# A linear-attention block in split float16: biases in four column groups, and y of the last batch turned by TensorE

### What does this kernel compute?

```python
xn = _ln(x, ln_w, ln_b)
q = xn @ Wq + bq
k = xn @ Wk + bk + (1.0 - src_mask) * -1000000.0
q = softmax(q.reshape(b, t, h, dh), axis=-1)
k = softmax(k.reshape(b, t, h, dh), axis=1)
v = ((xn @ Wv + bv) * src_mask).reshape(b, t, h, dh)
att = einsum('bnhd,bnhl->bhdl', k, v)
y = einsum('bnhd,bhdl->bnhl', q, att).reshape(b, t, d)
emb_out = (silu(emb) @ W_emb + b_emb)[:, None, :]
scale, shift = split(emb_out, 2, axis=2)
hh = _ln(y, ln2_w, ln2_b) * (1.0 + scale) + shift
out = x + silu(hh) @ W_out + b_out
```

### What was edited?

Four things. (1) The bias products of `ln_b` with the weights run as four 32-column groups of TensorE, one feature block in each; a copy by ScalarE and one product with `quarters` (one row of ones per group) add the groups up and spread them. (2) In the last batch y is normalised by VectorE, turned by TensorE in float32, and modulated in the turned layout with one scale and one bias per partition, by ScalarE for even tiles and VectorE for odd ones; tanh, silu and the split then write `hT` itself. (3) The low parts of Wk are made by GpSimd from a scaled copy, no longer by VectorE; the scalars behind the value scale are fewer. (4) Order: attention product ahead of the output product in the last batch, one block of the third batch's k ahead of the last y product of the second, and other orders of the first batch and its neighbours on all engines.

```diff
 PE, start
-            def bk_columns(columns):
-                for f in columns:
-                    for b in range(NF):
-                        pe.wait_ge(wk_loaded[b], 16)
-                        last = nc.tensor.matmul(BK_BANK[:, f:f + 1], wk_raw[:, b, f * P:(f + 1) * P],
-                                                par[:, ROW["ln_b"] + b:ROW["ln_b"] + b + 1], start=(b == 0), stop=(b == NF - 1))
-            def bias_row(dst, m, raw, done):
-                pe.wait_ge(w_loaded[m], 16)
-                product(dst, [(lnb_wide[:, b, :], raw[:, b, :]) for b in range(NF)]).then_inc(done, 1)
+            def bias_part(m, raw):
+                for b in range(NF):
+                    pe.wait_ge(wk_loaded[b] if m == "k" else w_loaded[m], 16)
+                    lanes = slice(b * P // NF, (b + 1) * P // NF)
+                    last = nc.tensor.matmul(PART_BANK[m][lanes, :], lnb_cols[:, b, :], raw[:, b, :], start=True, stop=True,
+                                            tile_position=(0, b * P // NF))
+                last.then_inc(part_done[m], 1)
+            def bk_columns():
+                pe.wait_ge(part_ready["k"], 1)
+                for f in range(NF):
+                    last = nc.tensor.matmul(BK_BANK[:, f:f + 1], PART_ROWS["k"][:, f * P:(f + 1) * P], quarters[:, 0:1], start=True, stop=True)
+            def bias_row(dst, m, done):
+                pe.wait_ge(part_ready[m], 1)
+                nc.tensor.matmul(dst, quarters[:], PART_ROWS[m], start=True, stop=True).then_inc(done, 1)
...
 ACT, start
+            def bias_part(m):
+                act.wait_ge(part_done[m], 1)
...
+                nc.scalar.activation(PART_ROWS[m], PART_BANK[m][:], ACT.Copy).then_inc(part_ready[m], 1)
...
 DVE, start
-            weight_low("k", wk_raw, wk_hi, wk_lo, (0, 1))
-            weight_low("k", wk_raw, wk_hi, wk_lo, (2, 3))
...
 POOL, start
             def first_body():
+                weight_low("k", wk_raw, wk_hi, wk_lo, wlo_ready)
                 weight_low("v", wv_scaled, wv_hi, wv_lo, wvqlo_ready)
...
 PE, steady and last batch
+                attention_products(i)
                 if i < B - 1:
-                    attention_products(i)
                     for t in range(NT):
                         out_product(i - 1, t, LOW)
                 else:
                     out_product(i - 1, 0, LOW)
-                    attention_products(i)
                 pe.wait_ge(attlo_ready, 2 * (i + 1))
                 for t in range(NT):
-                    if i == B - 1 and t == NT - 1:
+                    if i == B - 1 and t == 2:
                         out_product(i - 1, 1, LOW)
+                    elif i == B - 1 and t == NT - 1:
+                        out_product(i - 1, 2, LOW)
+                        last_turn(0)
+                    elif i == 1 and t == NT - 1:
+                        k_products(2, (0,))
                     y_product(i, t)
                 if i == B - 1:
-                    pe.wait_ge(mod_ready, NT * i + 1)
-                    out_product(i - 1, 2, LOW)
-                    pe.wait_ge(hlo_ready, NT * i + 1)
+                    last_turn(1)
                     out_product(i - 1, 3, LOW)
+                    last_turn(2)
...
-            pe.wait_ge(y_ready, NT * B)
             for t in range(NT):
-                out_product(B - 1, t, HIGH)
+                pe.wait_ge(res_ready, NT * (B - 2) + t + 1)
+                out_product(B - 1, t, LOW)
+                if t == 0:
+                    last_turn(3)
...
+            def last_turn(t):
+                pe.wait_ge(lastnorm_ready, t + 1)
+                for b in range(NF):
+                    last = nc.tensor.transpose(HIGH[t][:, b * P:(b + 1) * P], yhat[:, t, b * P:(b + 1) * P], ident[:])
+                last.then_inc(lastturn_done, 1)
...
 ACT, steady and last batch
-                for t in range(3):
+                for t in range(NT):
                     q_exp_high(i, t)
                 if i + 1 < B:
                     att_high(i)
-                    q_exp_high(i, 3)
...
+            def last_modulation(t):
+                act.wait_ge(modcol_ready, 1)
+                act.wait_ge(lastturn_done, t + 1)
+                for b in range(NF):
+                    nc.scalar.activation(yhat[:, t, b * P:(b + 1) * P], HIGH[t][:, b * P:(b + 1) * P], ACT.Identity,
+                                         scale=mod_cols[:, 0, b:b + 1], bias=mod_cols[:, 1, b:b + 1]).then_inc(lastmod_ready, 1)
...
+            def last_h_high(t):
...
+                nc.scalar.activation(hT[:, t, HI].rearrange("p b s -> p (b s)"), h[:, t, :], ACT.Copy).then_inc(hhi_ready, 1)
...
 DVE, steady and last batch
                     result(i - 1, 0, LOW)
+                    q_total(i, 3)
                     attention_low(i)
                     result(i - 1, 1, LOW)
-                    q_total(i, 3)
                     q_inverse(i)
...
                 else:
+                    attention_out(i)
+                    last_attention_high()
+                    attention_low(i)
                     q_total(i, 2)
-                    result(i - 1, 0, LOW)
-                    attention_out(i)
                     q_total(i, 3)
-                    attention_low(i)
                     q_inverse(i)
...
+            def normalised(t):
+                dve.wait_ge(yrstd_ready, last + t + 1)
+                nc.vector.tensor_scalar(yhat[:, t, :], yhat[:, t, :], y_mv[:, t, 0:1], y_rstd[:, t:t + 1], ALU.subtract,
+                                        ALU.mult).then_inc(lastnorm_ready, 1)
+            def odd_modulation(t):
+                dve.wait_ge(lastturn_done, t + 1)
+                for b in range(NF):
+                    nc.vector.tensor_scalar(yhat[:, t, b * P:(b + 1) * P], HIGH[t][:, b * P:(b + 1) * P], mod_cols[:, 0, b:b + 1],
+                                            mod_cols[:, 1, b:b + 1], ALU.mult, ALU.add).then_inc(lastodd_ready, 1)
```

More of the change, by code:

```diff
@@ L145, in attention_kernel @@
         w_v_top, mask_top_all, mod_top_all = top_all["v"][:, 0:1], top_all["k"][:, 1:2], top_all["mod"]
-        bv_top, v_bound, v_pow, v_inv, v_scale, v_scale2, v_eps, v_unscale = (scalar_column() for _ in range(8))
+        bv_top, v_bound, v_pow, v_inv, v_eps, v_unscale = (scalar_column() for _ in range(6))
         penalty, minus_penalty = scalar_column(), scalar_column()
@@ L177, in attention_kernel @@
         bk_done, bq_done, bv_done = sem("bk_done"), sem("bq_done"), sem("bv_done")
+        part_done = {m: sem(f"b{m}_part_done") for m in "kvq"}
+        part_ready = {m: sem(f"b{m}_part_ready") for m in "kvq"}
         bvrow_taken = sem("bvrow_taken")
@@ L301, in turn_h @@
                     sync.wait_ge(out_done, NT * (j - 1) + t + 1)
[L302 to L305, removed]
+                sync.wait_ge(hlo_ready, NT * j + t + 1)
                 turn(hT, h_split, t, h_turned[t])
@@ L317, in body @@
                     load_x(i + 2)
-                if i and i + 1 < B:
+                if i > 1 and i + 1 < B:
                     for t in range(NT):
@@ L348, in _ @@
                 body(i)
-            for t in range(NT):
-                turn_h(B - 1, t)
             store(B - 2)
@@ L407, in _ @@
             rstd_of_x0(0)
+            nc.gpsimd.memset(quarters[:], 0.0).then_inc(quarters_clear, 1)
+            pool.wait_ge(quarters_clear, 1)
+            for b in range(NF):
+                nc.gpsimd.memset(quarters[b * P // NF:b * P // NF + 1, :], 1.0).then_inc(quarters_ready, 1)
+                pool.wait_ge(quarters_ready, b + 1)
             rstd_of_x0(1)
+            nc.gpsimd.memset(att_hi[:], 0.0).then_inc(zero_ready, 1)
+            nc.gpsimd.memset(att_lo[:], 0.0).then_inc(zero_ready, 1)
             def h_low(j, t):
@@ L434, in first_body @@
             def first_body():
+                weight_low("k", wk_raw, wk_hi, wk_lo, wlo_ready)
                 weight_low("v", wv_scaled, wv_hi, wv_lo, wvqlo_ready)
-                for f in range(NF):
-                    k_low(0, f)
+                weight_low("q", wq_scaled, wq_hi, wq_lo, wvqlo_ready)
+                k_low(0, 0)
+                k_low(0, 1)
                 rstd_of_x(1)
-                weight_low("q", wq_scaled, wq_hi, wq_lo, wvqlo_ready)
+                k_low(0, 2)
+                k_low(0, 3)
                 for t in range(NT):
@@ L443, in first_body @@
                     q_low(0, t)
+                weight_low("o", wo_raw, wo_hi, wo_lo, wolo_ready)
+                k_low(1, 0)
+                k_low(1, 1)
                 rstd_of_x(2)
+                k_low(1, 2)
+                rstd_of_y(0)
+                k_low(1, 3)
+                for t in range(NT):
+                    x_low(2, t)
                 pool.wait_ge(bias_loaded, 16 * 3)
                 residual(0)
[L447 to L454, removed]
             def body(i):
                 if i > 1:
-                    rstd_of_y(slice(0, NT), NT * i, i - 1)
+                    rstd_of_y(i - 1)
```

(120 more changed lines are left out.)

198 lines of the change are left out of this document (104 added, 94 removed).

### What did one profiled run look like?

How to read it: one execution, slowest core, us unless ns; L and a number is a source line. 1 busy time by engine, 2 the same in 40 slices (tenths; PEclk the granted TensorE clock), 3 DMA queues, 4 the chain that set the end, 5 groups by cost and what they waited for, 6 DMA issues and landing times.

```text
span 800.1 us, 14183 instructions
## 1 busy us (share of the span) xinstructions
PE 772.9 (97%) x5017; PEld 392.0 (49%) x5017; DVE 717.5 (90%) x1392; ACT 494.1 (62%) x1168; POOL 399.8 (50%) x401
## 2 busy tenths in 40 slices
PE   6999789999999999999999999999999999999976
PEld 5445345454554545454454545445454544545442
DVE  5898999999899898989989898998989899998895
ACT  4568575585847567584746659474756847473651
POOL 1373955554536446453545546344555544454642
PEclk9999899999999999999999999999999999999989
DMA  9845866767667676757768675776868576483625
GB/s 321 289 87 125 180 108 176 135 164 162 122 169 156 173 141 154 163 122 175 146 172 158 164 142 142 154 152 170 153 165 145 151 157 128 119 164 88 132 53 159
DMA packets 292560, 122.75 MB, mean 153 GB/s; under 512 B 267820, under 2 KB 268536, under 8 KB 292488
## 3 DMA queue, kind: packets, MB, share of 16 engines
q1 hardware_dynamic: 292352, 121.74, 67.4%
q10 hardware_dynamic: 136, 0.10, 0.0%
HBM read 38.90 MB, written 16.84 MB: 70 GB/s over the span
## 4 chain that ended last, share of the span: by engine, by line
PE 81%; DVE 13%; ACT 2%; DMA 2%; issue 2%; POOL 1%; POOLq 0%; DVEq 0%; ACTq 0%; SPq 0%
PE bank L1214 74%; PE bank L1357 3%; DVE yhat L921 1%; DVE v_split L906 1%; PE bank L1291 1%; DMA hT<-xh_split 1%; DVE y_stats L981 1%; DVE yhat L976 1%; PE bank L1246 1%; DVE x_stats L723 1%; DVE yhat L914 1%; DVE kT L888 1%; DVE q_max L934 1%; DVE q L931 1%; DVE q_sum L940 1%
## 5 line engine op out<-in xcount | busy, mean ns | idle before, releaser
L1214 PE MATMUL bank<-wo_hi,hT 128*128 128x512 f16 x512 | 157.5, 383 | 5.9 <-DMA hT<-xh_split 4.9
L1214 PE MATMUL bank<-wv_hi,xT 128*128 128x512 f16 x512 | 156.5, 382 | 4.5 <-DVE yhat L976 4.5
L1214 PE MATMUL bank<-wq_hi,xT 128*128 128x512 f16 x512 | 155.1, 379 | 0.2 <-POOL wq_lo L427 0.2
L416 POOL TENSOR_TENSOR kq_split<-kT,kq_split 128x512 f16<-128x512 f32 x64 | 81.2, 1277 | 131.6 <-ACT kq_split L590 131.5
L603 ACT ACTIVATE q<-q,q_bias 128x64 f32<-128x64 f32 x512 | 128.7, 334 | 23.8 <-DVE q_bias L936 23.4
L1214 PE MATMUL bank<-xT,wk_hi 128*128 128x512 f16 x480 | 142.8, 379 | 0.0
L583 ACT ACTIVATE kT<-kT,k_bias 128x512 f32<-128x512 f32 x64 | 45.7, 714 | 155.9 <-DVE k_bias L897 155.9
L420 POOL TENSOR_TENSOR kq_split<-q,kq_split 128x512 f16<-128x512 f32 x64 | 74.3, 1160 | 117.4 <-ACT kq_split L607 117.4
L412 POOL TENSOR_TENSOR xh_split<-h,xh_split 128x512 f16<-128x512 f32 x63 | 79.1, 1265 | 57.8 <-ACT xh_split L578 57.8
L1214 PE MATMUL bank<-wv_lo,xT 128*128 128x512 f16 x256 | 98.0, 383 | 0.0
L1214 PE MATMUL bank<-wo_lo,hT 128*128 128x512 f16 x256 | 97.8, 382 | 0.0
(11 more groups left out here) (179 smaller groups left out, 1413.1 us busy)
## 6 DMA issues: line engine op xcount, KB each, us to landing
xin<-in_x SPq DMA_DIRECT2D x15, 1024.0 KB, 5.2
out<-xin SPq DMA_DIRECT2D x15, 1024.0 KB, 5.0
mod_all<-mod_rows_scratch SPq DMA_DIRECT2D x16, 512.0 KB, 4.2
mask_raw<-in_mask_BxSx_fk SPq DMA_DIRECT2D x16, 256.0 KB, 5.7
xin<-in_L_cond_W_emb SPq DMA_DIRECT2D x2, 1024.0 KB, 14.2
xin<-in_x SPq DMA_DIRECT2D x4, 256.0 KB, 4.0
h<-in_L_cond_Wk SPq DMA_DIRECT2D x4, 256.0 KB, 5.4
q<-in_L_cond_Wv SPq DMA_DIRECT2D x1, 1024.0 KB, 7.9
```

Of the source, the lines that this page charges most:

```text
L416: nc.gpsimd.tensor_tensor(k_split[:, f, LO], kT[:, f, :], k_split[:, f, HI], ALU.subtract).then_inc(klo_ready, 1)
L1214: last = nc.tensor.matmul(dst, left, right, start=(n == 0), stop=(n == len(pairs) - 1))
```

### What were the times without the change?

| what | us |
|---|---|
| median of 3 runs | 802.94 (802.13 to 803.12) |
| the profiled execution's own time | 801.88 |
| its span | 800.1 |
| PE busy | 772.9 (97%) |
| DVE busy | 717.5 (90%) |
| ACT busy | 494.1 (62%) |
| POOL busy | 399.8 (50%) |

### What was expected?

The prediction took TensorE to bound the steady batches, and TensorE, then VectorE, to fill the start. From 802.9 us it took 5.5 us for the start and 3 us for the end: 794.4 us, range 789 to 800.

### Faster or slower?

Run time went down by 0.59%.

The changed kernel takes 797.08 us (median of 7 runs, 796.64 to 799.45) against 802.47 us for the kernel before on the same chips: ratio 0.9941 (95% interval 0.9932 to 0.9950), 4.0 to 5.5 us faster. The profiled execution took 797.0 us, its span is 795.2 us.

What follows compares the result with a forecast made beforehand.

Steps and rivals of the forecast that it cites:

- The start: Start of the kernel: 8.7 us leave TensorE, but only what VectorE can follow from 46 to 114 us counts; 5.5 us gained.
- four groups side by side: Bias products in the start: four column groups side by side cost about 0.9 us instead of 3.4.
- All bias work on TensorE: Start: group products, spreading products and small key columns come to some 5.2 us, against 13.9 us before.
- The steady batches: Steady batches, 253 to 715 us: bound by TensorE, their work left alone by the change, so no term in the sum.
- the way to a slower kernel: Thirteen steady batches: later att_lo makes TensorE wait 0.8 us each, over 10 us added, about 805 us; chance of slower 0.10.
- The tail: Last 31 us: earlier att_lo and a shorter serial tail let TensorE run nearly without a gap; 3 us gained.
- an earlier att_lo: Tail: attention product ahead of the output product and high parts by VectorE bring att_lo about 2 us earlier.
- a shorter chain behind y: End of the kernel: the serial tail of power 1.08, low part 1.13 and DMA 3.21 us shrinks.
- four turns of y: Tail: the four turns of y add about 1 us each on TensorE.
- the wait for turned h: End of the kernel: TensorE waits 4.9 us for turned h, after 4.3 us for att_lo.

### Why was the prediction right in its total, and where a step missed?

The change made the kernel 5.4 us faster (802.47 to 797.08 us; ratio 0.9941, 0.9932 to 0.9950); 8.5 us were forecast, and the time lies inside the range of 789 to 800, which was wide enough to hold a loss of 4.3 us that the sum did not have. In the traces the start gained 5.3 us, ten steady batches lost 4.3, and the end gained 3.9.

**The main cause of the gain is the four column groups of the bias products.** With these alone taken back, the kernel took 804.63 us, 7.5 us more than changed and 0.27% more than the kernel before (interval of the ratio 1.0017 to 1.0038). Of the 7.5 us, 6.2 had come by batch 4; about 1.2 us in the traces lie in a tail with the same code. Full-width products in the new scheme also cost more than the old bias work, since the spreading products stay; so 7.5 us is what the groups are worth inside the changed kernel, and against the kernel before the start gained 5.3 us.

**The start (forecast 5.5 us, seen 5.3, to about 1 us).** The prediction read from the embedding product, already in column groups, that four groups side by side cost 0.9 us in place of 3.4, and took it that only part of the saving would get through the stretch behind, where VectorE was busy 63.9 of 68 us. The first held for two of the three group products (about 1.0 us each); the key's, the first, took 1.86 us, for a reason that stays open. All bias work on TensorE came to about 6.4 us, not 5.2. The 5.5 us were chosen between 2.7 and the 8.7 us that were to leave TensorE, not added up, so their nearness is partly luck. In the chain of waits after, the query bias's group product is this row, against 3.43 us:

```profile
24.11 1.00 PE bank L1317 x8
```

The Trainium skill, TensorEngine Tiling (Array Packing), section Theoretical Speedup, gives up to 4 times for a small dimension of at most 32; the trace has 3.4 times here. The first attention product came 10.1 us earlier, that of batch 2 5.4 and that of batch 4 5.3 us. The rest was lost in the first two batches, with VectorE busy 66.25 of 68 us from 46 to 114 us; that VectorE is the cause is argued and not shown. The saving of the groups alone came through: without them the first attention product was 6.3 us later and that of batch 4 6.2 us. The other edits of the start (the low parts of Wk on GpSimd, the new orders) were not run one by one.

**The steady batches (forecast: left alone; seen: 4.3 us lost in ten batches).** This is the step that failed. The sum took TensorE's full stretch from 253 to 715 us as untouched, because its own products are. But y needs att_hi and att_lo, the high and low parts of the attention sums, and the change also moves, in every steady batch, the fourth q exponential ahead of att_hi, and the fourth q sum ahead of att_lo. TensorE then waits for att_lo. The prediction named this as the way to a slower kernel, at 0.8 us a batch, and gave it no term. It cost 0.43 us a batch (46.13 to 46.56). With that order alone put back the kernel took 793.61 us, ratio 0.9892 (0.9877 to 0.9907) to the kernel before, and att_lo no longer stopped TensorE in the steady batches; most periods were 46.13 us again. 794.4 plus 4.3 us would have been 798.7; the tail, 0.9 us better than forecast, brings that to 797.8.

**Why it cost anything.** Before, att_lo was ready 4.9 us before TensorE needed it, which looks like ample slack for 2.6 us of exponential and copy. In the new place it started 3.5 us later behind the attention product (10.0 against 6.5 us). That place also put it beside GpSimd's last q low part and its bias additions, and there two operations of 0.41 us took 1.17 and 1.39 us, 1.7 us more together. In batch 13 they ended at 679.55 us and TensorE went on at 679.60, 0.4 us late; without the 1.7 us they would have ended about 1.4 us before TensorE could first have gone on, at about 679.2. That last step is arithmetic and was not isolated: moving GpSimd's additions away, in two places tried, brought the second att_lo back to 0.42 us and left TensorE almost no wait for it, but put the additions beside other VectorE work and made the kernel 3.45% and 2.42% slower than before.

**The tail (forecast 3 us, seen 3.9).** The prediction counted an earlier att_lo and a shorter chain behind y, and charged 1 us on TensorE for each of four turns of y, which took 0.6 us. It also took 4.9 us as the wait for turned h; that is the whole span's total, and 2.6 us of it stood behind batch 14's attention product. The gain is not plainly a sum of two terms. The earlier attention part alone, in the kernel before, brought nothing (ratio 1.0002, 0.9993 to 1.0011), since TensorE still ended on a DMA-turned h. The turn by TensorE without the attention part left the stretch from batch 14's attention product to the end 0.6 us shorter in the trace than before (85.0 against 85.6 us), both together 3.9; but by the median times the changed kernel loses only 1.6 us (1.0 by the ratios) without the attention part. One part of the gain shows in the granted clock: before, TensorE was idle 4.3 us in front of y, the clock stood at 0.50 (1.2 GHz) from 769.4 to 774 us, and the y products of the first three tiles took 3.8 us; after, with 2.6 us of idle time, the clock stayed at 1.00 (2.4 GHz), and those of the first two tiles took 1.35 us. The idle time alone doesn't settle whether the clock falls: with the column groups taken back the same tail had 2.5 us of idle time, the clock did fall (0.91 where it was 1.00), and the stretch to the end took 83.0 us in place of 81.7. So the split within the tail stays rough. How much TensorE's turn alone brings was not timed in a kernel of its own.

### What carries over to other kernels?

Products with few columns can run side by side in column groups: here four groups took about 1.0 us in place of 3.43 (the first set 1.86). What of it reaches the steady batches is read at their first product and not in the start. A saving in the ends is easily paid for in the loop: a reorder that costs 0.4 us in each of ten batches took back 4.3 of 9.2 us here, so compare the period of the loop first. When an operation is moved, look at what GpSimd does at its new place: slack counted with the old duration may not be there.

### What did the hardware show?

VectorE operations with both tensors in SBUF, and even a 128x8 tensor_scalar, ended only when or after a GpSimd addition or low part running beside them did: q_bias 0.17 us alone and 1.08 us beside it, the v low part 0.74 and 1.82, att_lo 0.41 and 1.39. A tensor_reduce (0.69) and scalar_tensor_tensor with one operand in PSUM (0.75) weren't touched. GpSimd's additions were lengthened too: 1.27 us in the mean between the q low parts, 1.37 in the changed kernel, 1.58 beside VectorE's centring. The Trainium skill, SBUF — State Buffer, section Who interferes with whom, says that a VectorE instruction with two SBUF inputs contends with a GpSimd one that reads SBUF, that tensor_scalar can, in a mode that takes both ports, where the later one is blocked for the whole of the other's instruction, and that tensor_reduce never does on this chip. These traces agree: q_bias ended within 0.05 us of the addition. Which mode q_bias ran in, no run shows. Not expected was the price: moving 5.6 us a batch of off-path GpSimd work about 9 to 14 us earlier, or about 11 us later, counted from the attention product, made the kernel 25 and 33 us slower than changed.
